# A linear-attention and MoE kernel: one norm's scaling and two products of the routing weights made by GpSimd, joined by one VectorE addition

## The diff under test

GpSimd gets three products in each round: `ex` times the mask (128x256), `gm` times `rstd` (128x512, with `rstd` broadcast along each tile), and `ex` times the reciprocal sum into `xw` (128x256). They stand in its order after the third norm's small steps, after the reciprocal deviations, and behind that, all ahead of the two additions that make the next `r`. VectorE loses the two products of `ex`, and its four fused multiply-adds of `gm` become one addition of 128x512; the four of `gl` now come first. New waits guard `ex` and `esum`, which GpSimd now reads.

```diff
@@ pool
+            m = k - 3
+            if 0 <= m < self.N:
+                ...
+                pool.wait_ge(s["pick"], 5 * m + 2)
+                pool.wait_ge(s["ex_sb"], m + 1)
+                pool.wait_ge(s["mask_sb"], m + 1)
+                g.tensor_tensor(by_half(ex), by_half(ex), mask, ALU.mult).then_inc(s["pick"], 1)
             n = k - 1
             if 0 <= n < self.N:
...
                 g.tensor_tensor(b["rstd"][:, :], b["rstd"][:, :], b["mhalf"][:, :], ALU.pow).then_inc(s["rstd"], 1)
+                gm3 = b["gm"][:, :].rearrange("p (j d) -> p j d", d=D)
+                pool.wait_ge(s["gm_sb"], n + 1)
+                pool.wait_ge(s["rstd"], n + 1)
+                g.tensor_tensor(gm3, gm3, bcast_last(b["rstd"][:, 0:NT], D), ALU.mult).then_inc(s["gm_scaled"], 1)
+            if 0 <= m < self.N:
+                pool.wait_ge(s["pick"], 5 * m + 5)
+                if m >= 2:
+                    pool.wait_ge(self.xw_stored[m % 2], 32 * (m // 2))
+                g.tensor_tensor(b[f"xw{m % 2}"][:, :, D:ROW], ex, bcast_last(b["esum"][:, :], E0), ALU.mult).then_inc(s["w_sb"], 1)
             n = k
             if n < self.N:
@@ dve
             def from_top():
+                if m >= 2:
+                    dve.wait_ge(s["w_sb"], m - 1)
...
-            if 0 <= m < self.N:
-                dve.wait_ge(s["ex_sb"], m + 1)
-                dve.wait_ge(s["mask_sb"], m + 1)
-                v.tensor_tensor(by_half(ex), by_half(ex), mask, ALU.mult).then_inc(s["pick"], 1)
             if 0 <= n < self.N:
                 gain("l", n)
             if 0 <= m < self.N:
                 dve.wait_ge(s["pick"], 5 * m + 3)
+                if m:
+                    dve.wait_ge(s["w_sb"], m)
                 v.tensor_reduce(b["esum"][:, :], ex, AX.X, ALU.add).then_inc(s["pick"], 1)
                 dve.wait_ge(s["pick"], 5 * m + 4)
                 v.reciprocal(b["esum"][:, :], b["esum"][:, :]).then_inc(s["pick"], 1)
-                dve.wait_ge(s["pick"], 5 * m + 5)
-                if m >= 2:
-                    dve.wait_ge(self.xw_stored[m % 2], 32 * (m // 2))
-                v.tensor_tensor(b[f"xw{m % 2}"][:, :, D:ROW], ex, bcast_last(b["esum"][:, :], E0), ALU.mult).then_inc(s["w_sb"], 1)
@@ add_norms
-                for name, at in (("m", 0), ("l", NT)):
-                    dve.wait_ge(s[f"g{name}_sb"], n + 1)
-                    if name == "l":
-                        dve.wait_ge(s["add"], 2 * n + 1)
-                    for j in range(NT):
-                        c = slice(j * D, (j + 1) * D)
-                        ins = v.scalar_tensor_tensor(out=r[:, c], in0=b["g" + name][:, c], scalar=b["rstd"][:, at + j:at + j + 1], in1=r[:, c], op0=ALU.mult, op1=ALU.add)
-                    ins.then_inc(s["add"], 1)
+                dve.wait_ge(s["gl_sb"], n + 1)
+                for j in range(NT):
+                    c = slice(j * D, (j + 1) * D)
+                    ins = v.scalar_tensor_tensor(out=r[:, c], in0=b["gl"][:, c], scalar=b["rstd"][:, NT + j:NT + j + 1], in1=r[:, c], op0=ALU.mult, op1=ALU.add)
+                ins.then_inc(s["add"], 1)
+                dve.wait_ge(s["add"], 2 * n + 1)
+                dve.wait_ge(s["gm_scaled"], n + 1)
+                v.tensor_tensor(r[:, :], r[:, :], b["gm"][:, :], ALU.add).then_inc(s["add"], 1)
```

More of the change, by code:

```diff
@@ L129, in __init__ @@
             xT_mm xT_sb q_mm negq eq q_sb feat_sb featT_mm featT_sb kv_mm kvs_sb num_mm z_step msg_sb msgT_mm msgT_sb
-            hT_mm m2_mm hT_sb var_m gm_sb l_mm var_l gl_sb var_eps rstd r_half r_step add st3 mv3 rstd3_step
+            hT_mm m2_mm hT_sb var_m gm_sb l_mm var_l gl_sb var_eps rstd gm_scaled r_half r_step add st3 mv3 rstd3_step
             x1_sb x1T_mm x1T_kept lgt_mm lg_sb pick d_sb ex_sb mask_sb w_sb maskT_mm maskT_sb rank_mm key_sb""".split()}
@@ L240, in pool, with by_half @@
                 g.tensor_tensor(b["nmu"][:, :], b["nmu"][:, :], b["rstd3"][:, :], ALU.mult).then_inc(s["rstd3_step"], 1)
+            m = k - 3
+            if 0 <= m < self.N:
+                ex = b[f"ex{m % 2}"][:, :].rearrange("p (j e) -> p j e", e=E0)
+                mask = b["mask"][:, m // 4, :, :, m % 4, :]
+                def by_half(ap):
+                    return ap.rearrange("p j (h e) -> p j h e", h=2)
+                pool.wait_ge(s["pick"], 5 * m + 2)
+                pool.wait_ge(s["ex_sb"], m + 1)
+                pool.wait_ge(s["mask_sb"], m + 1)
+                g.tensor_tensor(by_half(ex), by_half(ex), mask, ALU.mult).then_inc(s["pick"], 1)
             n = k - 1
```

## What the kernel has to compute

```python
def _L0_attn_ref(x, Wq, Wm, W1, W2, g1, b1, g2, b2):     # x: 8 x 512 x 128
    q = (x @ Wq).reshape(B, L, H, d)
    feat = jax.nn.elu(q) + 1.0
    KV = jnp.einsum('nshd,nshv->nhdv', feat, q / L)
    Ksum = feat.sum(axis=1)
    Z = 1.0 / (jnp.einsum('nlhd,nhd->nlh', feat, Ksum) + ATTN_EPS)
    msg = (jnp.einsum('nlhd,nhdv,nlh->nlhv', feat, KV, Z) * L).reshape(B, L, D) @ Wm
    x = x + _layernorm(msg, g1, b1)
    return x + _layernorm(jax.nn.relu(msg @ W1) @ W2, g2, b2)

# first step of the mixture of experts: 64 experts, top 8, weights normed to sum 1
    probs = jax.nn.softmax(x @ router_w.T, axis=-1)
    topk_w, topk_ids = jax.lax.top_k(probs, K)
    topk_w = topk_w / jnp.sum(topk_w, axis=-1, keepdims=True)
```

## Baseline

| | |
|---|---|
| time, median of 3 | 654.58 us (653.23 to 655.98) |
| the profiled execution's own time | 654.94 us |
| its span | 652.8 us |
| busy: PE, DVE, ACT, POOL | 560.4, 463.9, 305.5, 434.3 us |
| the first stage | about the first 138 us; a round takes 13.1 us around 80 us, some 15 us in the two rounds with the routing keys |
| 82 to 98 us: PE, DVE, ACT, POOL busy | 14.13, 13.58, 10.06, 8.51 of 16 us |
| stores of `xw` between 40 and 130 us, issue to landing | median 3.2 us (gather rows) and 3.6 us (base rows), longest 5.0 us |

### One profiled run, no edit

How to read it: one execution, slowest core, us unless ns; L and a number is a source line. 1 busy time by engine, 2 the same in 40 slices (tenths; PEclk the granted TensorE clock), 3 DMA queues, 4 the chain that set the end, 5 groups by cost and what they waited for, 6 DMA issues and landing times.

```text
span 652.8 us, 10359 instructions
## 1 busy us (share of the span) xinstructions
PE 560.4 (86%) x3195; PEld 456.9 (70%) x3195; DVE 463.9 (71%) x1566; ACT 305.5 (47%) x825; POOL 434.3 (67%) x478
## 2 busy tenths in 40 slices
PE   4978888699257877898899999999999999999993
PEld 4777677555146665677687887878878788787772
DVE  1568787879959423476676879778787787876872
ACT  3656765439302111225364735636356364563440
POOL 5554353318575576438887988979979799753673
PEclk9989999979655555589999999999999999999996
DMA  4697654749420111142330030300303100000000
GB/s 129 168 328 272 259 207 189 283 126 247 99 79 30 50 55 51 41 161 107 128 130 1 9 138 8 138 2 9 138 10 99 38 10 10 1 18 1 10 8 16
DMA packets 47224, 62.03 MB, mean 95 GB/s; under 512 B 13026, under 2 KB 39873, under 8 KB 46146
## 3 DMA queue, kind: packets, MB, share of 16 engines
q1 hardware_dynamic: 44610, 56.15, 26.8%
q0 software_dynamic: 2560, 5.23, 2.8%
HBM read 35.16 MB, written 24.13 MB: 91 GB/s over the span
## 4 chain that ended last, share of the span: by engine, by line
PE 50%; DVE 18%; issue 5%; POOL 3%; another core or an unknown queue 2%; ACT 1%; DMA 1%; POOLq 0%; DVEq 0%
PE pair L1421 8%; PE pair L1423 8%; PE pair L1422 8%; PE pair L1754 5%; DVE c_g L1222 2%; PE pair L1764 2%; PE pair L1533 2%; PE pair L1469 2%; PE pair L1543 2%; DVE cand L1950 2%; PE pair L2060 2%; POOL c_acc L934 2%; DVE keyT L1952 2%; PE pair L1538 2%
## 5 line engine op out<-in xcount | busy, mean ns | idle before, releaser
L934 POOL TENSOR_TENSOR c_acc<-c_acc,c_g 128x512 f32<-128x512 f32 x112 | 144.5, 1291 | 37.8 <-DVE c_g L1222 30.5
L1070 ACT ACTIVATE c_sg<-pair 128x256 f32<-128x256 f32 x256 | 95.5, 386 | 93.0 <-PE pair L1423 90.2
L1222 DVE SCALAR_TENSOR_TENSOR c_g<-pair,c_comb,c_sg 128x256 f32<-128x256 f32 x224 | 100.4, 478 | 27.3 <-ACT c_sg L1070 23.2
L1421 PE MATMUL pair<-c_w_hi,c_x3h 128*128 128x512 f32 x256 | 109.0, 426 | 12.2 <-DVE c_g L1222 11.3
L1423 PE MATMUL pair<-c_w_hi,c_x3l 128*128 128x512 f32 x256 | 100.9, 394 | 0.0
L1422 PE MATMUL pair<-c_w_lo,c_x3h 128*128 128x512 f32 x256 | 100.8, 394 | 0.0
L1421 PEld LDWEIGHTS pair<-c_w_hi,c_x3h 128*128 128x128 f32 x256 | 48.2, 188 | 23.5 <-DVE c_g L1222 14.1
L1423 PEld LDWEIGHTS pair<-c_w_hi,c_x3l 128*128 128x128 f32 x256 | 48.1, 188 | 11.3
L1422 PEld LDWEIGHTS pair<-c_w_lo,c_x3h 128*128 128x128 f32 x256 | 48.3, 189 | 8.0
L1832 POOL DMA_INDIRECT routed_rows<-x1T_all,dest_row x32 | 31.8, 993 | 27.4 <-DVE x1T_all L1744 19.5
L1827 POOL DMA_INDIRECT rows_all<-token_rows,tok_row x32 | 31.4, 980 | 14.8 <-issue 9.5
(11 more groups left out here) (373 smaller groups left out, 1495.4 us busy)
## 6 DMA issues: line engine op xcount, KB each, us to landing
routed_rows<-rows_all SPq DMA_DIRECT2D x8, 2048.0 KB
c_c<-routed_rows SPq DMA_DIRECT2D x7, 2048.0 KB, 7.8
token_rows<-a_xw SPq DMA_DIRECT2D x8, 384.0 KB, 2.8
a_x<-in_L_attn_x SPq DMA_DIRECT2D x8, 256.0 KB, 3.3
base_all<-a_xw SPq DMA_DIRECT2D x8, 256.0 KB, 3.2
c_c<-routed_rows SPq DMA_DIRECT2D x4, 512.0 KB, 5.1
out<-c_outb SPq DMA_DIRECT2D x16, 128.0 KB, 1.8
wgu_late<-in_L_ffn_w_gate SPq DMA_DIRECT2D x4, 480.0 KB, 7.6
```

The lines of the kernel that those rows point to most:

```text
L934: g.tensor_tensor(acc, acc, b["g"][:, (2 * uf + i) % 4, :, :], ALU.add).then_inc(s["acc"], 1)
L1070: a_.activation(b[f"sg{q % 2}"][:, x, :], self.pair[q % 2][:, x, H1:2 * H1], SIG).then_inc(s["sig"], 1)
L1222: v.scalar_tensor_tensor(out=dst, in0=self.pair[q % 2][:, x, 0:H1], scalar=b[f"comb{uf}"][:, j * E1 + e:j * E1 + e + 1], in1=b[f"sg{q % 2} ...
L1421: t.matmul(dst, w_hi, x_hi, start=start, stop=False)
```

## Expected

It took a ring of waits, no full engine, to bound the first stage. Late stores losing 2.3 us against 1.0 us of gain kept made it 1.3 us slower: 655.7 us, range 652.6 to 658.8.

## On the chip

The edit cost 1.0% of the run time.

The change made the kernel slower. The median went from 653.22 us before to 660.39 us (10 runs each); the ratio is 1.0101, with a 95% interval of 1.0083 to 1.0119. One run after, of 729.35 us at a mean granted clock of 0.711, was in a slower state and is left out of the ratio. The profiled execution after took 658.17 us with a span of 656.2 us.

A forecast was written before the change was run, and what follows sets the result against it.

The forecast's parts named there:

- The weight product comes off the ring and gives 0.42 us in five rounds: First stage: VectorE no longer makes the product of ex by the reciprocal sum; 0.42 us in five rounds, 2.1 us.
- the ring: First stage: cycle of waits through VectorE, TensorE, ScalarE and GpSimd, back to VectorE's next messages, said to set the round.
- The masking product saves nothing: VectorE's product of ex by the mask lay ahead of an idle wait for the square sums; moving it saves nothing.
- The multiply-adds end just as ScalarE's exponential does: VectorE's two sets, 2.17 and 1.14 us, end with the exponential; shortening them gains little while attention runs.
- the 0.2 us that it hoped to gain in the last norm round: Last norm round: shorter multiply-adds on VectorE may be worth 0.2 us there.
- The late load and stores cost 1.5 us in one round and 0.4 us in two: GpSimd's last addition ends 1.3 to 1.7 us later, delaying load and xw stores; rounds 3, 4, 5 lose 2.3 us.
- the forecast's loss of 1.3 us: Whole kernel: 2.3 us lost to late stores against 1.0 us kept from two rounds and the tail; within the noise.

The follow-up runs named there:

- the kernel with only the routing products moved: Against the kernel before, GpSimd makes only the two products of ex; gm is added by four multiply-adds on VectorE as before; 652.49 us, ratio 1.0023.

## Looking back

### Why the prediction was wrong

It forecast 655.7 us, no change within noise; the kernel took 660.39 us against 653.22 before, 1.0% slower.

A round is the time from VectorE's messages of one sequence to its messages of the next.

**The main cause.** GpSimd's products and additions and VectorE's instructions that read two tensors from SBUF did not run side by side. In the changed kernel GpSimd works without a break (a product of 1.04 us, one of 0.66, additions of 1.08 and 1.27) exactly while VectorE adds the second norm. Each of VectorE's four multiply-adds of 128 columns, 0.34 us when free, waits for the end of one of those four, so that together they take 3.96 us in place of 1.14. The features start 5.28 us behind the messages and not 4.04 us, and that makes the round 13.82 us in place of 13.07; it was still 13.83 us with the stores of `xw` issued ahead of the load, so that nothing waited for one. With the same multiply-adds reading one operand from PSUM and nothing of GpSimd's changed they took 1.12 us. With GpSimd's product exchanged for a power of a 128x4 tile, busy for 1.01 us too, they took 1.49 us. The Trainium skill, SBUF — State Buffer, section Who interferes with whom, says that a VectorE instruction with two SBUF inputs contends with a GpSimd instruction that reads SBUF; by its section SBUF: two separate sides, whichever starts first gets the port pair that the two share for the whole instruction. The products and additions here agree, to within 0.2 us for each of the four.

**The second limit.** GpSimd's last addition ends 4.2 us behind the reciprocal deviations and no longer 2.4, and the load of x and the stores queued behind it come later by as much. With the multiply-adds freed alone, the kernel was no faster (660.08 us, ratio 1.0138, 1.0067 to 1.0210), as ScalarE then waited 2.1 to 2.3 us for a store in two rounds and 1.0 us in a third, and these rounds stayed at 13.9 to 14.15 us. With the stores issued ahead of the load alone, the ratio was 1.0076 (1.0040 to 1.0112) and the round 13.83 us. With both it was 1.0006 (0.9977 to 1.0036) and the round 12.58 us. So in the rounds around the middle of the stage either limit alone is enough for the loss.

**Step by step.**

- *The weight product comes off the ring and gives 0.42 us in five rounds.* This was right in kind: messages start 0.49 us earlier after ScalarE's write of `xw` (4.41 in place of 4.90 us). The 0.42 us are the product, the rest a shorter hand-over. But no round is shorter for it, as VectorE lost more behind the messages than it had gained ahead of them.
- *The masking product saves nothing, since it stood ahead of an idle wait.* Right: VectorE's idle time before the second gain grew from 16.8 to 20.1 us over the stage.
- *The multiply-adds end just as ScalarE's exponential does, so making them shorter gains little.* This is the step that failed. It took for granted that they would get shorter. They got longer, 4.65 us with the addition in place of 3.31. The trace of before had the warning in it: two groups of the same four instructions took 2.17 and 1.14 us, and the difference was one multiply-add of 1.38 us that lay beside GpSimd's second addition. The prediction used these numbers as prices without asking why they differ, and moved three more GpSimd instructions (two products and the first addition) beside them at no charge. The same hold turned the 0.2 us that it hoped to gain in the last norm round into a loss of 0.6 us: the multiply-adds with the addition end 3.0 us behind the reciprocal deviations and no longer 2.4.
- *The late load and stores cost 1.5 us in one round and 0.4 us in two.* The mechanism was right: GpSimd's last addition came 1.8 us later, where 1.3 to 1.7 were forecast, and with the multiply-adds freed these three rounds took 14.15, 14.03 and 13.92 us, 2.7 us more than before in all. In the changed kernel, though, the stores added only 0.2 us in two rounds (14.03 and 14.05 us against 13.82), because VectorE was already late by nearly as much. The three rounds lost 2.5 us there, near the 2.3 us forecast for the stores, but the hold made most of it; that these numbers are near each other is luck.
- *Left out: the round in which GpSimd also prepares a later stage.* There GpSimd itself is the limit, as ScalarE's wait for the third norm shows (2.40 us before, 3.44 after), and its 1.14 us product went onto the path: 15.76 in place of 14.40 us. In the kernel with only the routing products moved, where GpSimd makes no product in that round, it stayed at 14.40 us.
- *The forecast's own addition.* Added to the 654.58 us before, the forecast's loss of 1.3 us gives 655.9 us and not 655.7; this is a slip of 0.2 us.

**The sum.** In the two traces the change costs 1.36 + 0.62 + 0.96 + 0.75 + 0.82 us in five rounds, gets 1.41 us back in the next, and loses another 1.1 us behind it, 0.6 us of them in the last norm, where the multiply-adds took 2.28 us beside GpSimd's products: the last routing key is written at 146.92 in place of 142.88, 4.0 us later. The 1.41 us are a round of the kernel before at a granted clock of 0.72, which the trace of after has at 1.00. With that round left out of the sum the loss is 5.4 us, against 7.2 us by which the medians differ. The remaining 1.8 us are not placed: the execution profiled before was 1.7 us above its median (654.94 and 653.22 us), the one after 2.2 us below (658.17 and 660.39 us), and in which rounds the clock falls in other executions of these two kernels is not known.

### What to carry to other kernels

Before moving a tensor operation to GpSimd, look at what VectorE runs beside it: here those that read two tensors from SBUF waited for the end of GpSimd's product or addition, and in a chain of short ones each waited for another GpSimd instruction (four of 0.34 us took 3.96 us). A group of equal instructions with unequal durations in the trace (1.38 us among 0.34 us here) is the sign to look for. If one limit is taken away and nothing moves, look at what now ends last, and try both at once before dropping the idea.

### What the runs showed of the hardware

- VectorE isn't held by all of GpSimd's work. Two powers on tiles of 8 and 4 columns (1.64 and 1.01 us) let it pass: in the kernel before, the weight product with both operands in SBUF ran at 0.42 us at 82.26, inside a power that lasted from 81.37 to 83.01, and beside the other power three multiply-adds took 0.34 us each, while the fourth, beside GpSimd's weight product, took 0.70. By the Trainium skill, SBUF — State Buffer, section SBUF: two separate sides, the instruction that starts first has the shared port pair for its whole length; for the powers these runs differ from that, and the measurement decides. Whether the operation or the small tile makes the difference isn't shown.
- It works in both directions. With the multiply-adds freed, VectorE's joining addition came first (88.91, GpSimd's at 89.09), and GpSimd's addition took 1.49 us in place of 1.08.
- An operand in PSUM is enough to pass: four multiply-adds of 128 columns took 1.12 us beside GpSimd's product, 3.96 us with that operand in SBUF.
